# Attention with a routed low-rank expert layer, one core: banks, splits and sums dealt out anew

## The chip, the cores and the metric

The kernel runs on one core of one Trainium2 chip. The metric is the device time of one execution in microseconds (us), the median of the runs.

## The reference

x is 4 sequences of 1024 tokens with 512 features, 16 heads of 32, all in fp32.

```python
# B, S, D, H, HD = 4, 1024, 512, 16, 32;  E, R = 8, 64
xq, xk, xv = [(x @ w.T).reshape(B, S, H, HD) for w in (wq, wk, wv)]
scores = jnp.einsum('bqhd,bkhd->bhqk', xq, xk)
probs = jax.nn.softmax(scores, axis=-1)
att = jnp.einsum('bhqk,bkhd->bqhd', probs, xv).reshape(B, S, D) @ wo.T
x = layernorm(x + att)

logits = x @ Wr.T + br                       # 8 experts
p = jax.nn.softmax(logits, axis=-1)
idx, weight = jnp.argmax(p, axis=-1), jnp.max(p, axis=-1)
h = jnp.einsum('nd,erd->ner', x, A)
y = jnp.einsum('ner,eor->neo', h, Bw) / 64
x = layernorm(x + y[idx] * weight)           # the chosen expert of each token
```

## The kernel before

The work goes in 32 slots, one for each pair of heads of each sequence, eight to a sequence, and a slot has 32 halves. In every half TensorE makes one 128x512 piece of the scores (ScalarE takes its exponential into P) and one piece of the scores of a later slot for the row maxima (VectorE reduces it; these pieces take turns in three PSUM banks, mx). GpSimd sums the P tiles for the denominators, and TensorE multiplies P by V into the bank pv. Between these, a plan spreads the other pieces over the halves: projections of the next sequence (qk, v; x and the weights are split into a high and a low part, and a product is three fp32r matmuls), the output projection (o), and of the sequence before the expert layer (t1 and t2 transposes, lg logits, h and z products). All these pieces take turns in two banks, w. After the last slot a closing stretch does what is left of the last sequence. The order of each engine's instructions is fixed by the plan, so a piece whose bank or operand isn't free holds up all behind it on TensorE.

Of the kernel before, what the change touches and what calls it, by code (L numbers as in the profile page):

```python
# [6 lines left out]
def build_attention_lora_moe_block(nc, xT, x, wqT, wkT, wvT, woT, aT, bT, wrT, br, out):  # L7
# [43 lines left out]

    CHUNKS = {"qk": PASSES * KT, "v": PASSES * KT, "o": KT, "part": KT - 1, "h": KT, "z": KT, "t1": 1, "t2": 1, "lg": 1, "den": 1}
# [11 lines left out]
    def expert_pieces(b, fill):  # L64

        fill = list(fill)
        some = [len(fill) * (n + 1) // (KB + 2) - len(fill) * n // (KB + 2) for n in range(KB + 2)]

        def take(n):
            return [fill.pop(0) for _ in range(some[n])]  # L70

        at = KB * b
        pieces = [("t1", at)] + take(0) + [("lg", at), ("h", at), ("t1", at + 1)] + take(1) + [("t2", at)]
        for t in range(KB):
            if t + 1 < KB:
                pieces += [("lg", at + t + 1), ("h", at + t + 1)]
            pieces += ([("z", at + t)] if t + 1 < KB else [])
            if t + 2 < KB:
                pieces.append(("t1", at + t + 2))
            if t + 1 < KB:  # L80
                pieces.append(("t2", at + t + 1))
            pieces += take(t + 2)
        return pieces + fill + [("z", at + KB - 1)]
# [14 lines left out]

    PLAN, FROM, TO, SPLIT_AT = {}, {}, {}, {}
    for batch in range(B):  # L100
        at, final = PAIRS * batch, batch + 1 == B
        if batch == 0:
            for n in range(3):
                PLAN[at + n] = qks(0, 4 + 4 * n, 4)
            TO[at] = 24
            PLAN[at + 3], FROM[at + 3] = qks(1, 0, 2), 18
            PLAN[at + 4], PLAN[at + 5], PLAN[at + 6] = qks(1, 2, 5), qks(1, 7, 4), qks(1, 11, 4)
            PLAN[at + 7] = qks(1, 15, 1) + tiles("v", 1, 0, 4)
        else:
            PLAN[at] = tiles("v", batch, 4, 4) + tiles("o", batch - 1, 0, 2)  # L110
            PLAN[at + 1] = tiles("o", batch - 1, 2, 6)
            fill = qks(batch + 1, 0, 13) if not final else []
            for n, pieces in enumerate(spread(expert_pieces(batch - 1, fill), [1] * 5)):
                PLAN[at + 2 + n] = pieces
            PLAN[at + 7] = tiles("part", 0, 0, 6) if final else qks(batch + 1, 13, 3) + tiles("v", batch + 1, 0, 4)
        if not final:
            SPLIT_AT[batch + 1] = at + (1 if batch else 3)
# [7 lines left out]
    AT, ENDS = {}, {}  # L125
    ORDER = [piece for piece in OPENING if piece[0] != "max_t"]
    for s in range(SLOTS):
# [8 lines left out]
        ORDER += PLAN[s]  # L136
# [4 lines left out]
    for half in range(HALVES * SLOTS):  # L141
        s, h = divmod(half, HALVES)
        if s < 2:
            late = 3 * s
# [19 lines left out]
    ADDS_BEFORE = [sum(adds(q) for q in range(s)) for s in range(SLOTS + 1)]  # L164
# [13 lines left out]
    TURN, turn = {}, 0  # L178
    for g in range(MAXES):
        TURN[g], turn = turn, turn + 1  # L180
    TURN["max_t", 0], turn = turn, turn + 1
    for half in range(HALVES * SLOTS):
        s, h = divmod(half, HALVES)
        for g in ITEMS[half]:
            TURN[g], turn = turn, turn + 1
        if h == MAX_AT and s < LAST:
            TURN["max_t", s + 1], turn = turn, turn + 1
        if s and h == den_at(s):
            TURN["den", s - 1], turn = turn, turn + 1
    TURNS = turn  # L190
# [29 lines left out]
    with ctx:  # L220
# [12 lines left out]
        def sem(name):  # L233
# [25 lines left out]
        lsb, lmax, nlmax = sb("lsb", [128, E]), sb("lmax", [128, 1]), sb("nlmax", [128, 1])  # L259
        lexp, lsum, lrec = sb("lexp", [128, E]), sb("lsum", [128, 1]), sb("lrec", [128, 1])  # L260
        eq, eqm, gate = sb("eq", [128, E]), sb("eqm", [128, 1]), sb("gate", [128, E])
# [6 lines left out]
        x_hi, x_lo = sem("x_hi"), sem("x_lo")  # L268
# [12 lines left out]
        add_done, den_done = sem("add_done"), sem("den_done")  # L281
# [5 lines left out]
        lg_ready, lg_copied, h_ready = sem("lg_ready"), sem("lg_copied"), sem("h_ready")  # L287
        nlmax_done, lexp_done, gate_step, hm_done = sem("nlmax_done"), sem("lexp_done"), sem("gate_step"), sem("hm_done")
# [5 lines left out]
                    "t2": hmT_done, "lg": lg_copied}  # L294
        BANK, BEFORE = {}, {}
        for n, piece in enumerate(ORDER):
            BANK[piece], BEFORE[piece] = w[n % 2], ORDER[n - 2] if n > 1 else None
        ring = [w[len(ORDER) % 2], mx[0], mx[1], mx[2], sc[0], sc[1], w[1 - len(ORDER) % 2]]
# [41 lines left out]
        def adds_until(v):  # L340
            p, k = divmod(v, UNITS)
            return ADDS_BEFORE[p] + (k if k < 2 else k - 2) + 1

        CONSTS = 4 + 3 + E
# [4 lines left out]
        def _(sp):  # L349
# [88 lines left out]
            def load_max(q):  # L438
                sp.wait_ge(mx_done, TURN["max_t", q] + 1)
# [5 lines left out]
            def spread_den(s):  # L445

                sp.wait_ge(mx_done, TURN["den", s] + 1)
# [27 lines left out]
            load_first(1)  # L475
            for i in range(2):
                load_stack(1, i)
            load_raw(2, slice(256, D))
            load_max(0)
            for half in range(HALVES * SLOTS):  # L480
# [8 lines left out]
                for n in ends(half - 10, "z"):  # L489
# [11 lines left out]
                if SPLIT_AT.get(b + 1) == s and h in (3, 9):  # L501
                    sp.wait_ge(sc_ready, half)
                    load_x(b + 1, h // 9)
# [20 lines left out]
        def _(pool):  # L524
# [14 lines left out]
            def add(s, k):  # L539
                unit, i = UNITS * s + k, k % 2  # L540
                pool.wait_ge(exp_done, 2 * unit + 2)
# [9 lines left out]
                else:  # L551
                    pool.wait_ge(add_done, ADDS_BEFORE[s] + k - 3)
# [36 lines left out]

            added = deviations = 0  # L590
            for half in range(HALVES * SLOTS):
# [16 lines left out]
        def _(pe):  # L608
            def begin(piece, last):

# [64 lines left out]
            def lg(n, _, bank):  # L675
# [28 lines left out]
            def den(s, _, bank=None):  # L704
                if bank is None:
                    bank = mx[TURN["den", s] % NMX]
                    pe.wait_ge(mx_done, TURN["den", s] - NMX + 1)
                pe.wait_ge(add_done, ADDS_BEFORE[s + 1])
                for n in range(1 + tail(s)):
# [8 lines left out]
            def max_t(q):  # L718
                pe.wait_ge(comb_done, q + 1)
                turn = TURN["max_t", q]  # L720
                pe.wait_ge(mx_done, turn - NMX + 1)
                pe.transpose(mx[turn % NMX][0:2 * KB, 0:128], mm[:, :, :].rearrange("p i a -> p (i a)"), ident[:, :]).then_inc(mt_ready, 1)
# [3 lines left out]
            def max_item(g):  # L726
# [8 lines left out]
                if TURN[g] >= NMX:  # L735
                    pe.wait_ge(mx_done, TURN[g] - NMX + 1)
                pe.matmul(mx[TURN[g] % NMX][:, :], stack(q, i)[0:3 * HD, 1, 128 * qb:128 * qb + 128],  # L737
# [38 lines left out]
            for half in range(HALVES * SLOTS):  # L776
# [13 lines left out]
                if c == 1:  # L790
                    for kb in blocks(s, k):
                        out_block(s, kb)
                for kind, n, chunk in AT.get(half, ()):
# [5 lines left out]
            pe.wait_ge(mx_done, TURNS)  # L799
# [10 lines left out]
        def _(act):  # L810
# [18 lines left out]
            def exp(unit, c):  # L829
                if c == 0 and unit >= NP:  # L830
                    old, k = divmod(unit - NP, UNITS)
                    act.wait_ge(pv_done, (unit - NP) // 2 + 1)
                    if k < adds(old) + 2:
                        act.wait_ge(add_done, adds_until(unit - NP))
# [23 lines left out]
            def copy_max(q):  # L858
# [3 lines left out]
                act.activation(mrow[:, 0, :], mx[TURN["max_t", q] % NMX][0:2 * KB, 0:128], ACT.Copy).then_inc(mhi_done, 1)  # L862
# [7 lines left out]
            def copy_hmT(n, bank):  # L870
# [3 lines left out]
                act.activation(hmT[:, :], bank[:, :], ACT.Copy).then_inc(hmT_done, 1)  # L874

            def softmax_sum(n):
                act.wait_ge(nlmax_done, n + 1)
                act.activation(lexp[:, :], lsb[:, :], ACT.Exp, bias=nlmax[:, :], accum_out=lsum[:, :]).then_inc(lexp_done, 1)
# [24 lines left out]
            for n in range(2, 6):  # L903
                copy_v(n)
                slice_high(2 + n)
            copy_max(0)
            for n in range(6, KB):
                copy_v(n)
            for half in range(HALVES * SLOTS):
# [16 lines left out]
                b, m = s // PAIRS, half % HALVES - 10  # L926
                if SPLIT_AT.get(b + 1) == s and m >= 0 and m % 2 == 0 and m // 2 < 2 * KT:
                    x_high(b + 1, m // 2)
                for n in ends(half - 2, "lg"):
                    softmax_sum(n)  # L930
                for kind in ("o", "z"):
                    for late in (6, 7):
                        for n in ends(half - late, kind):
                            if n % 2:
                                layer_norm(kind, n - 7 + late)
            copy_out(LAST)
            for kind, n in CLOSING:
# [6 lines left out]
                elif kind == "lg":  # L944
                    softmax_sum(n)
# [9 lines left out]
        def _(dve):  # L955
            def max_item(g):
# [3 lines left out]
                dve.tensor_reduce(mxc[:, q % 2, at:at + 1], mx[TURN[g] % NMX][:, :], AX.X, ALU.max).then_inc(mx_done, 1)  # L960
                if m == MAXES - 1:
                    dve.wait_ge(mx_done, TURN[g] + 1)
# [5 lines left out]
            def max_lo(q):  # L968
                dve.wait_ge(mhi_done, q + 1)
                dve.tensor_tensor(mrow[:, 1, :], mx[TURN["max_t", q] % NMX][0:2 * KB, 0:128], mrow[:, 0, :].bitcast(f32),  # L970
                                  ALU.subtract).then_inc(mx_done, 1)

            def x_low(b, m):
# [3 lines left out]
                dve.tensor_tensor(xT_s[:, 1, kt, at], xT_f[:, 1, kt, at], xT_s[:, 0, kt, at].bitcast(f32), ALU.subtract).then_inc(x_lo, 1)  # L977

# [9 lines left out]
            def copy_den(s):  # L988
# [3 lines left out]
                dve.tensor_copy(den_s[:, :], mx[TURN["den", s] % NMX][:, :]).then_inc(mx_done, 1)  # L992
# [6 lines left out]
            def reciprocal(s):  # L999
# [3 lines left out]
                dve.reciprocal(spread_s[:, :], spread_s[:, :]).then_inc(rec_done, 1)  # L1003

# [38 lines left out]
            def add_experts(n, bank):  # L1043
                b, t = divmod(n, KB)
                dve.wait_ge(z_ready, n + 1)
                dve.tensor_tensor(res(b)[:, t, :], bank[:, :], res(b)[:, t, :], ALU.add).then_inc(z_added, 1)
# [3 lines left out]
            def largest_logit(n, bank):  # L1050
                at = 5 * n
# [137 lines left out]
```

## Time and profile before

| what | before |
|---|---|
| time, median of 3 runs (lowest to highest) | 1588.32 us (1582.56 to 1593.73) |
| the profiled execution's own time | 1584.57 us |
| its span | 1582.8 us |
| TensorE matmul busy | 1503.6 us (95%), mean granted clock 0.984 |
| VectorE busy | 1008.5 us (64%) |
| ScalarE busy | 780.5 us (49%) |
| GpSimd busy | 1159.1 us (73%) |
| chain that ended last | TensorE 81%, VectorE 9%, issue 3%, DMA 3%, GpSimd 2% |

The span is what the profiler saw from first to last instruction. Busy times are sums over all stretches, and matmuls are pipelined, so a busy TensorE isn't one at its peak. The chain is followed back from the last instruction to whatever released each step.

### The profile page before, as it was taken

The page shows a single profiled execution, that of the slowest core. Times are in us where ns is not written, and L with a number is a line of the kernel's source. Part 1 is how long each engine was busy: PE and PEld are TensorE (multiplying, and loading weights), DVE is VectorE, ACT ScalarE, POOL GpSimd, SP SyncE. Part 2 cuts the span into 40 slices and gives each one's busy share as a digit, 9 for nine tenths or more (in the row PEclk, how much of TensorE's full clock was granted, in tenths as well). Part 3 has the DMA queues.
Part 4 walks back from the last instruction along what each step waited for, and adds up shares of the span by engine and source line. Part 5 has one row for each costly group of instructions (what it writes and reads, how often), then busy time and mean ns, then how long its engine had stood idle before and what let it go on. Part 6 is the DMA issues. An engine that isn't in the chain of part 4 may idle for free.

```text
span 1582.8 us, 20393 instructions
## 1 busy us (share of the span) xinstructions
PE 1503.6 (95%) x6856; PEld 845.9 (53%) x6856; DVE 1008.5 (64%) x1764; ACT 780.5 (49%) x1421; POOL 1159.1 (73%) x644
## 2 busy tenths in 40 slices
PE   7699979999999999999998999999999999999998
PEld 5555546666545555556654555555665444453354
DVE  6657676665685767656568667665656777763443
ACT  3245545555454444455545454454554555554332
POOL 0257877999976768777888776778888888889601
PEclk9889989999999999999999999999999999999999
DMA  7244625554423223236342224143633212220001
GB/s 220 60 147 148 200 74 154 151 158 128 118 63 83 61 80 101 68 102 218 99 132 47 68 68 117 51 127 91 198 101 101 48 40 52 52 62 21 8 6 49
DMA packets 80215, 153.12 MB, mean 97 GB/s; under 512 B 19040, under 2 KB 26224, under 8 KB 79728
## 3 DMA queue, kind: packets, MB, share of 16 engines
q1 hardware_dynamic: 78720, 150.24, 33.0%
q8 instruction: 55, 0.90, 0.2%
q0 software_dynamic: 336, 1.07, 0.2%
q10 hardware_dynamic: 1056, 0.52, 0.1%
q14 instruction: 48, 0.39, 0.1%
HBM read 102.52 MB, written 48.49 MB: 95 GB/s over the span
## 4 chain that ended last, share of the span: by engine, by line
PE 81%; DVE 9%; issue 3%; DMA 3%; POOL 2%; SPq 1%; ACT 1%; POOLq 0%; ACTq 0%; DVEq 0%
PE w L621 16%; PE pv L759 14%; PE sc L747 13%; PE mx L737 13%; PE w L700 5%; PE w L687 5%; PE w L656 5%; DVE mxc L960 3%; PE mx L714 2%; DVE xT_s L977 1%; PE w L680 1%; PE w L664 1%; DMA r_f<-wkT 1%; DVE gate L1070 1%; PE mx L700 1%
## 5 line engine op out<-in xcount | busy, mean ns | idle before, releaser
L960 DVE TENSOR_REDUCE mxc<-mx 128x1 f32<-128x512 f32 x1024 | 683.3, 685 | 443.5 <-PE mx L737 441.4
L838 ACT ACTIVATE P<-sc 128x512 f32<-128x512 f32 x1024 | 600.5, 597 | 593.0 <-PE sc L747 574.8
L553 POOL TENSOR_TENSOR Psum<-Psum,P 128x1024 f32<-128x1024 f32 x296 | 701.2, 2397 | 51.0 <-ACT P L838 48.1
L747 PE MATMUL sc<-stack 98*128 98x512 f32 x1024 | 541.3, 531 | 6.7 <-ACT P L838 6.3
L737 PE MATMUL mx<-stack 96*128 96x512 f32 x1024 | 407.3, 403 | 17.8 <-DVE mxc L960 16.0
L747 PEld LDWEIGHTS sc<-stack 98*128 98x128 f32 x1024 | 194.5, 190 | 156.4 <-issue 77.2
L737 PEld LDWEIGHTS mx<-stack 96*128 96x128 f32 x1024 | 196.3, 192 | 127.6 <-issue 60.2
L759 PE MATMUL pv<-P,V 128*32 128x512 f32 x2048 | 262.8, 610 | 0.0
L550 POOL TENSOR_TENSOR Psum<-P 128x1024 f32<-128x1024 f32 x50 | 118.1, 2380 | 152.9 <-PE mx L714 116.0
L621 PE MATMUL w<-xT_s,wqk_s 128*128 128x512 f32 x624 | 199.4, 413 | 21.4 <-DVE xT_s L977 10.3
L621 PEld LDWEIGHTS w<-xT_s,wqk_s 128*128 128x128 f32 x624 | 116.1, 193 | 93.2 <-issue 63.2
L621 PE MATMUL w<-wide,xT_s 128*128 128x512 f32 x384 | 116.6, 405 | 4.2 <-ACT V L850 4.2
L553 POOL TENSOR_TENSOR xT_s_f<-xT_s_f,P 128x1024 f32<-128x1024 f32 x46 | 107.9, 2368 | 11.8 <-ACT P L838 11.2
L687 PE MATMUL w<-wide_f,yT 128*128 128x512 f32 x216 | 112.4, 608 | 0.0
L700 PE MATMUL w<-wide_f,hmT 128*128 128x512 f32 x208 | 108.4, 606 | 0.0
L759 PEld LDWEIGHTS pv<-P,V 128*32 128x32 f32 x2048 | 47.7, 109 | 112.0 <-issue 87.3
L656 PE MATMUL w<-wo_s,attT_f 128*128 128x512 f32 x196 | 103.4, 609 | 0.0
L621 PEld LDWEIGHTS w<-wide,xT_s 128*128 128x128 f32 x384 | 72.0, 192 | 35.8 <-issue 15.9
L585 POOL TENSOR_TENSOR attT_f<-pv_s,den_s 64x512 f32<-64x512 f32 x62 | 79.3, 1280 | 13.1 <-issue 4.9
L553 POOL TENSOR_TENSOR wo_s<-wo_s,P 128x1024 f32<-128x1024 f32 x32 | 77.9, 2468 | 2.1 <-ACT P L838 1.3
L562 POOL TENSOR_TENSOR ve<-mv,eps_s 128x2 f32<-128x2 f32 (+1 forms) x33 | 6.4, 195 | 91.2 <-DVE mv L1028 91.2
L687 PEld LDWEIGHTS w<-wide_f,yT 128*128 128x128 f32 x216 | 38.0, 189 | 37.6 <-issue 25.3
(130 smaller groups left out, 1112.6 us busy)
## 6 DMA issues: line engine op xcount, KB each, us to landing
stack<-qk_parts SPq DMA_DIRECT2D x186, 256.0 KB, 4.3
qk_parts<-split SPq DMA_DIRECT2D x64, 512.0 KB, 3.4
wqk_s<-wqk_parts SPq DMA_DIRECT2D x24, 512.0 KB, 4.8
xT_s_f<-xT SPq DMA_DIRECT2D x8, 1024.0 KB, 5.8
den_s<-den_parts SPq DMA_DIRECT2D x124, 64.0 KB, 2.1
r_f<-x SPq DMA_DIRECT2D x3, 2048.0 KB, 9.9
out<-r_f SPq DMA_DIRECT2D x12, 512.0 KB, 3.1
wide<-wv_parts SPq DMA_DIRECT2D x2, 2048.0 KB, 8.8
```

What stands on the lines that cost most here:

```text
L550: pool.tensor_tensor(sums(s)[:, i, :], P[:, (unit - 2) % NP, :], P[:, unit % NP, :], ALU.add).then_inc(add_done, 1)
L553: pool.tensor_tensor(sums(s)[:, i, :], sums(s)[:, i, :], P[:, unit % NP, :], ALU.add).then_inc(add_done, 1)
L585: pool.tensor_tensor(attT[64 * (p % 2):64 * (p % 2) + 64, p // 2, 512 * c:512 * c + 512], pv_s[64 * c:64 * c + 64, s % 2, :], den_s[64 * c ...
L621: return pe.matmul(bank[:, :], weights[i], moving[j], start=(c == 0), stop=(c == PASSES * KT - 1))
L656: done = pe.matmul(bank[:, :], attT[:, kt, 128 * t:128 * t + 128], wo_s[:, kt, :], start=(kt == 0 or only), stop=(kt == KT - 1))
L687: done = pe.matmul(bank[:, :], yT[:, 128 * kt:128 * kt + 128], a_s[:, kt, :], start=(kt == 0), stop=(kt == KT - 1))
L700: done = pe.matmul(bank[:, :], hmT[:, 128 * kt:128 * kt + 128], b_s[:, kt, :], start=(kt == 0), stop=(kt == KT - 1))
L737: pe.matmul(mx[TURN[g] % NMX][:, :], stack(q, i)[0:3 * HD, 1, 128 * qb:128 * qb + 128], stack(q, i)[0:3 * HD, 0, 512 * c:512 * c + 512], s ...
L747: pe.matmul(sc[c][:, :], stack(s, i)[0:KS, 0, 128 * kb:128 * kb + 128], stack(s, i)[0:KS, 1, 512 * c:512 * c + 512], start=True, stop=True ...
L759: done = pe.matmul(pv[at:at + HD, :], V[:, kb, HD * head:HD * head + HD], P[:, (UNITS * s + 2 * kb + i) % NP, 512 * c:512 * c + 512], star ...
L838: act.activation(P[:, unit % NP, 512 * c:512 * c + 512], sc[c][:, :], ACT.Exp).then_inc(exp_done, 1)
L960: dve.tensor_reduce(mxc[:, q % 2, at:at + 1], mx[TURN[g] % NMX][:, :], AX.X, ALU.max).then_inc(mx_done, 1)
```

## The change

- x of sequence 1 is split in slot 3, one tile a half, VectorE reading x from PSUM, where TensorE has passed it (`xi`, an identity matmul, 8 tiles). x of sequences 2 and 3 is split in slots 9 and 17, one tile every four halves, and the low part is GpSimd's.
- The plan of the first sequence has one qk piece in slot 3, four in each of slots 4 to 6, three and one v in slot 7, and seven v in slot 8; the output projection then begins in slot 9.
- The pieces t1, t2 and lg (and xi) take turns with the maxima in the three banks mx, and no longer in w.
- P times V is done two blocks of keys at a time everywhere; before, slots 2 to 6 of the sequences 1 to 3 did one block at a time.
- The bias of the logits is added by a matmul of one row, and the gate is worked out from the logits in PSUM. The mask needs no scale; 1/64 is applied by the copy of hmT and the inverse of the sum of exponentials where z is added.
- In the last slot VectorE takes every second of the sums of P.
- In the opening, slices 4 to 7 of the weights are split ahead of the first slot, and the stack of slot 1 is loaded ahead of the last raw weights. Layer norms and stores of the expert layer come four halves later.

```diff
+    SHORT = ("t1", "t2", "lg", "xi")
...
-        pieces = [("t1", at)] + take(0) + [("lg", at), ("h", at), ("t1", at + 1)] + take(1) + [("t2", at)]
+        pieces = [("t1", at)] + take(0) + [("lg", at), ("h", at), ("t1", at + 1)] + take(1)
         for t in range(KB):
...
+            pieces += ([("z", at + t - 1)] if t else []) + [("t2", at + t)]
+            pieces += ([("lg", at + t + 1)] if t + 1 < KB else []) + take(t + 2)
+            pieces += ([("h", at + t + 1)] if t + 1 < KB else []) + ([("t1", at + t + 2)] if t + 2 < KB else [])
...
-            PLAN[at + 3], FROM[at + 3] = qks(1, 0, 2), 18
-            PLAN[at + 4], PLAN[at + 5], PLAN[at + 6] = qks(1, 2, 5), qks(1, 7, 4), qks(1, 11, 4)
-            PLAN[at + 7] = qks(1, 15, 1) + tiles("v", 1, 0, 4)
+            PLAN[at + 3], FROM[at + 3] = qks(1, 0, 1), 18
+            for n in range(3):
+                PLAN[at + 4 + n] = qks(1, 1 + 4 * n, 4)
+            PLAN[at + 7] = qks(1, 13, 3) + tiles("v", 1, 0, 1)
         else:
...
+            whole = 1 if batch == 1 else 4
+            outputs = tiles("o", batch - 1, 0, KB)
+            first = 0 if batch == 1 else 2
+            PLAN[at] = tiles("v", batch, whole, KB - whole) + outputs[:first]
+            PLAN[at + 1] = outputs[first:6 + first]
...
+    LOAD_X, X_HIGH, X_PASS, X_LOW = {}, {}, {}, {}
+    for batch in range(1, B):
+        at = HALVES * (PAIRS * (batch - 1) + (3 if batch == 1 else 1))
+        for c in range(2):
+            LOAD_X[at + ((1, 9) if batch == 1 else (3, 9))[c]] = batch, c
+        for m in range(2 * KT):
+            place = at + (10 + m + 3 * (m // KT) if batch == 1 else 9 + 4 * m)
+            X_HIGH[place - (batch == 1)] = X_LOW[place + 1] = batch, m
+            if batch == 1:
+                X_PASS[place] = batch, m
...
-            late = 3 * s
+            late = 5 * s
...
-        if s >= PAIRS and 2 <= s % PAIRS < PAIRS - 1:
-            return ((k - 3) // 2,) if k % 2 and k >= 3 else ()
         return ((k - 5) // 2, (k - 3) // 2) if k % 4 == 1 and k >= 5 else ()
...
         def add(s, k):
...
-                if h % 2 and 2 <= h // 2 < adds(s) + 2:
+                if h % 2 and 2 <= h // 2 < adds(s) + 2 and (s < LAST or h % 4 == 1):
                     add(s, h // 2)
                     added += 1
+                if half in X_LOW and X_LOW[half][0] > 1:
+                    x_low(*X_LOW[half])
...
+            def take_turn(what):
+
+                turn = TURN[what]
+                if turn >= NMX:
+                    old, n = TURNS[turn - NMX]
+                    if old in SHORT:
+                        pe.wait_ge(FREED_BY[old], n + 1)
+                    else:
+                        pe.wait_ge(mx_done, FREES[old, n])
+                return BANK[what]
...
-                    done = pe.matmul(bank[:, 0:E], yT[:, 128 * kt:128 * kt + 128], wr_s[:, kt, :], start=(kt == 0), stop=(kt == KT - 1))
-                done.then_inc(lg_ready, 1)
+                    pe.matmul(bank[:, 0:E], yT[:, 128 * kt:128 * kt + 128], wr_s[:, kt, :], start=(kt == 0), stop=False)
+                pe.matmul(bank[:, 0:E], one_row[:, :], br_s[0:1, :], start=False, stop=True).then_inc(lg_ready, 1)
...
+            def xi(b, m):
+                c, kt = divmod(m, KT)
+                bank = take_turn(("xi", 2 * KT * b + m))
+                pe.wait_ge(x_loaded[c], 16 * (b + 1))
+                pe.matmul(bank[:, :], ident[:, :], xT_f[:, 1, kt, 512 * c:512 * c + 512], start=True, stop=True).then_inc(xi_ready, 1)
...
+            def x_low_passed(b, m):
...
+                dve.tensor_tensor(xT_s[:, 1, kt, at], BANK["xi", n][:, :], xT_s[:, 0, kt, at].bitcast(f32), ALU.subtract).then_inc(x_lo, 1)
...
+            def last_add(k):
...
+                    dve.tensor_tensor(sums(LAST)[:, 1, :], sums(LAST)[:, 1, :], P[:, unit % NP, :], ALU.add).then_inc(last_added, 1)
...
             def largest_logit(n, bank):
...
-                dve.tensor_tensor(lsb[:, :], bank[:, 0:E], br_s[:, :], ALU.add).then_inc(lg_copied, 1)
...
+                dve.scalar_tensor_tensor(out=eq[:, :], in0=bank[:, 0:E], scalar=lmax[:, :], in1=rank[:, :],
+                                         op0=ALU.is_ge, op1=ALU.mult).then_inc(eq_done, 1)
+                dve.wait_ge(eq_done, n + 1)
+                dve.tensor_reduce(eqm[:, :], eq[:, :], AX.X, ALU.max).then_inc(eqm_done, 1)
...
-                dve.tensor_scalar(gate[:, :], eq[:, :], eqm[:, :], lrec[:, :], ALU.is_equal,
-                                  ALU.mult).then_inc(gate_step, 1)
...
-                                         in0=bank[:, :].rearrange("p (e r) -> p e r", e=E), scalar=SCALING,
-                                         in1=gate[:, :].unsqueeze(2).to_broadcast([128, E, R]),
-                                         op0=ALU.mult, op1=ALU.mult).then_inc(hm_done, 1)
+                                         in0=eq[:, :].unsqueeze(2).to_broadcast([128, E, R]), scalar=eqm[:, :],
+                                         in1=bank[:, :].rearrange("p (e r) -> p e r", e=E),
+                                         op0=ALU.is_equal, op1=ALU.mult).then_inc(hm_done, 1)
...
+            for j in range(4, SLICES):
+                slice_low(j)
             for half in range(HALVES * SLOTS):
...
-                if s == 0 and h in (2, 4, 6, 8):
-                    slice_low(3 + h // 2)
```

## Rows read from the trace of the kernel before

**Rows 1.** Timeline of TensorE, a light slot: start us, us, what, idle before.

```profile
556.68 0.65 PE L694 MATMUL w<-ident,hm 128*128 128x128 f32 x4 [0.94 <-DVE r_f L1046]
...
559.82 1.06 PE L759 MATMUL pv<-P,V 128*32 128x512 f32 x8
...
569.93 0.95 PE L680 MATMUL w<-wr_s,yT 128*128 128x8 f32 x8
```

**Rows 2.** The chain that ended last: start us, us, what.

```profile
740.43 1.85 PE pv L759 x16
...
1568.12 3.43 PE w L700 x8
```

**Rows 3.** Busy time by stage: slot 3, slot 9, the last slot.

```profile
192.00:240.00 48.00, 39.23 (x179) 20.03 (x175) 33.82 (x47) 23.85 (x44) 34.91 (x15) 0.86 0.38 108
...
432.00:480.00 48.00, 44.91 (x176) 20.82 (x175) 39.58 (x63) 26.03 (x46) 36.56 (x26) 0.96 0.24 70
...
1440.00:1488.00 48.00, 44.32 (x178) 17.83 (x182) 7.05 (x14) 22.67 (x40) 42.56 (x23) 0.93 0.06 18
```

The columns of rows 3 are the stretch, its length, the busy us (and instructions) of TensorE matmul, TensorE weight load, VectorE, ScalarE and GpSimd, then the granted clock, the DMA share and GB/s.

More of the change, by code:

```diff
@@ L95, in spread @@
         return out
-    PLAN, FROM, TO, SPLIT_AT = {}, {}, {}, {}
+    PLAN, FROM, TO = {}, {}, {}
     for batch in range(B):
@@ L135, in build_attention_lora_moe_block @@
             spent += cost(kind)
-        ORDER += PLAN[s]
+        ORDER += [piece for piece in PLAN[s] if piece[0] not in SHORT]
     ITEMS, made = {}, MAXES
@@ L162, in adds @@
         return UNITS - 2 - 2 * tail(s)
-    ADDS_BEFORE = [sum(adds(q) for q in range(s)) for s in range(SLOTS + 1)]
+    ADDS_BEFORE = [sum(adds(q) // (1 + (q == LAST)) for q in range(s)) for s in range(SLOTS + 1)]
     def den_at(s):
@@ L171, in blocks, with next_turn @@
     def blocks(s, k):
-        if s >= PAIRS and 2 <= s % PAIRS < PAIRS - 1:
-            return ((k - 3) // 2,) if k % 2 and k >= 3 else ()
         return ((k - 5) // 2, (k - 3) // 2) if k % 4 == 1 and k >= 5 else ()
-    TURN, turn = {}, 0
+    TURNS, TURN, FREES, frees = [], {}, {}, 0
+    def next_turn(what):
+        TURN[what], FREES[what] = len(TURNS), frees + (what[0] not in SHORT)
+        TURNS.append(what)
+        return FREES[what]
     for g in range(MAXES):
-        TURN[g], turn = turn, turn + 1
-    TURN["max_t", 0], turn = turn, turn + 1
+        frees = next_turn(("max", g))
+    frees = next_turn(("max_t", 0))
     for half in range(HALVES * SLOTS):
@@ L184, in build_attention_lora_moe_block @@
         for g in ITEMS[half]:
-            TURN[g], turn = turn, turn + 1
+            frees = next_turn(("max", g))
         if h == MAX_AT and s < LAST:
-            TURN["max_t", s + 1], turn = turn, turn + 1
+            frees = next_turn(("max_t", s + 1))
         if s and h == den_at(s):
-            TURN["den", s - 1], turn = turn, turn + 1
-    TURNS = turn
+            frees = next_turn(("den", s - 1))
+        if half in X_PASS:
+            batch, m = X_PASS[half]
+            frees = next_turn(("xi", 2 * KT * batch + m))
+        for kind, n, _ in AT.get(half, ()):
+            if kind in SHORT:
+                frees = next_turn((kind, n))
     FIRST = KB * (B - 1)
@@ L258, in build_attention_lora_moe_block @@
         ve, nmean, rstd, nmr = sb("ve", [128, 2]), sb("nmean", [128, 2]), sb("rstd", [128, KB]), sb("nmr", [128, KB])
-        lsb, lmax, nlmax = sb("lsb", [128, E]), sb("lmax", [128, 1]), sb("nlmax", [128, 1])
-        lexp, lsum, lrec = sb("lexp", [128, E]), sb("lsum", [128, 1]), sb("lrec", [128, 1])
-        eq, eqm, gate = sb("eq", [128, E]), sb("eqm", [128, 1]), sb("gate", [128, E])
+        lmax, nlmax, one_row = sb("lmax", [128, 1]), sb("nlmax", [128, 1]), sb("one_row", [1, 128])
+        lexp, lsum, lrec = sb("lexp", [128, E]), sb("lsum", [128, 2]), sb("lrec", [128, 4])
+        eq, eqm = sb("eq", [128, E]), sb("eqm", [128, 1])
         sc, mx, w = [ps(f"sc{i}") for i in range(2)], [ps(f"mx{i}") for i in range(NMX)], [ps(f"w{i}") for i in range(2)]
@@ L286, in build_attention_lora_moe_block @@
         y_done, t1_ready, yT_done = sem("y_done"), sem("t1_ready"), sem("yT_done")
-        lg_ready, lg_copied, h_ready = sem("lg_ready"), sem("lg_copied"), sem("h_ready")
-        nlmax_done, lexp_done, gate_step, hm_done = sem("nlmax_done"), sem("lexp_done"), sem("gate_step"), sem("hm_done")
+        lg_ready, eq_done, h_ready = sem("lg_ready"), sem("eq_done"), sem("h_ready")
+        lmax_done, lexp_done, eqm_done, lrec_done, hm_done = (sem(n) for n in ("lmax_done", "lexp_done", "eqm_done", "lrec_done", "hm_done"))
         t2_ready, hmT_done, z_ready, z_added = sem("t2_ready"), sem("hmT_done"), sem("z_ready"), sem("z_added")
@@ L297, in build_attention_lora_moe_block @@
             BANK[piece], BEFORE[piece] = w[n % 2], ORDER[n - 2] if n > 1 else None
+        for turn, piece in enumerate(TURNS):
+            BANK[piece] = mx[turn % NMX]
         ring = [w[len(ORDER) % 2], mx[0], mx[1], mx[2], sc[0], sc[1], w[1 - len(ORDER) % 2]]
@@ L338, in norm_half, with summed @@
             return HALVES * (s + 2) + 4 if s and s % PAIRS == 0 else den_half(s) + 8
-        def adds_until(v):
+        def summed(v):
             p, k = divmod(v, UNITS)
-            return ADDS_BEFORE[p] + (k if k < 2 else k - 2) + 1
-        CONSTS = 4 + 3 + E
+            if p == LAST:
+                return (add_done, last_added)[k % 2], (ADDS_BEFORE[p] if k % 2 == 0 else 0) + max(k // 2, 1)
+            return add_done, ADDS_BEFORE[p] + (k if k < 2 else k - 2) + 1
+        CONSTS = 4 + 4 + E
         block = ctx.enter_context(nc.Block())
@@ L488, in _ @@
                         load_weights(n // 2 + 2)
-                for n in ends(half - 10, "z"):
+                for n in ends(half - 14, "z"):
                     if n % 2:
@@ L500, in _ @@
                     store_wv()
-                if SPLIT_AT.get(b + 1) == s and h in (3, 9):
+                if half in LOAD_X:
                     sp.wait_ge(sc_ready, half)
-                    load_x(b + 1, h // 9)
+                    load_x(*LOAD_X[half])
                 if h == 2 and p == 1 and b + 1 == B:
@@ L588, in normalise, with x_low @@
                 pool.wait_ge(norm_done, 2 * s + 2)
+            def x_low(b, m):
+                c, kt = divmod(m, KT)
+                at = slice(512 * c, 512 * c + 512)
+                pool.wait_ge(x_hi, 2 * KT * b + m + 1)
+                pool.tensor_tensor(xT_s[:, 1, kt, at], xT_f[:, 1, kt, at], xT_s[:, 0, kt, at].bitcast(f32), ALU.subtract).then_inc(x_lo, 1)
             added = deviations = 0
@@ L608, in _ @@
         def _(pe):
+            def take_turn(what):
[7 more added lines that the diff above has]
+                return BANK[what]
             def begin(piece, last):
+                if not last and piece[0] in SHORT:
+                    return take_turn(piece)
                 late = BEFORE["last", piece] if last else BEFORE[piece]
@@ L705, in den @@
                 if bank is None:
-                    bank = mx[TURN["den", s] % NMX]
-                    pe.wait_ge(mx_done, TURN["den", s] - NMX + 1)
+                    bank = take_turn(("den", s))
                 pe.wait_ge(add_done, ADDS_BEFORE[s + 1])
+                if s == LAST:
+                    pe.wait_ge(last_added, adds(s) // 2)
                 for n in range(1 + tail(s)):
@@ L719, in max_t @@
                 pe.wait_ge(comb_done, q + 1)
-                turn = TURN["max_t", q]
-                pe.wait_ge(mx_done, turn - NMX + 1)
-                pe.transpose(mx[turn % NMX][0:2 * KB, 0:128], mm[:, :, :].rearrange("p i a -> p (i a)"), ident[:, :]).then_inc(mt_ready, 1)
+                bank = take_turn(("max_t", q))
+                pe.transpose(bank[0:2 * KB, 0:128], mm[:, :, :].rearrange("p i a -> p (i a)"), ident[:, :]).then_inc(mt_ready, 1)
+            def xi(b, m):
+                c, kt = divmod(m, KT)
+                bank = take_turn(("xi", 2 * KT * b + m))
+                pe.wait_ge(x_loaded[c], 16 * (b + 1))
+                pe.matmul(bank[:, :], ident[:, :], xT_f[:, 1, kt, 512 * c:512 * c + 512], start=True, stop=True).then_inc(xi_ready, 1)
             KIND = {"qk": qk, "v": v, "o": o, "part": part, "t1": t1, "lg": lg, "h": h, "t2": t2, "z": z, "den": den}
@@ L734, in max_item @@
                     pe.wait_ge((loaded0[q % 3], loaded1[q % 2])[i], 48 * (q // (3, 2)[i] + 1))
-                if TURN[g] >= NMX:
-                    pe.wait_ge(mx_done, TURN[g] - NMX + 1)
-                pe.matmul(mx[TURN[g] % NMX][:, :], stack(q, i)[0:3 * HD, 1, 128 * qb:128 * qb + 128],
+                bank = take_turn(("max", g))
+                pe.matmul(bank[:, :], stack(q, i)[0:3 * HD, 1, 128 * qb:128 * qb + 128],
                           stack(q, i)[0:3 * HD, 0, 512 * c:512 * c + 512], start=True, stop=True).then_inc(mx_ready, 1)
@@ L792, in _ @@
                         out_block(s, kb)
+                if half in X_PASS:
+                    xi(*X_PASS[half])
                 for kind, n, chunk in AT.get(half, ()):
@@ L873, in copy_hmT, with softmax_sum @@
                     act.wait_ge(z_ready, n)
[L874 to L878, printed above, removed]
+                act.activation(hmT[:, :], bank[:, :], ACT.Copy, scale=SCALING).then_inc(hmT_done, 1)
+            def softmax_sum(n, bank):
+                act.wait_ge(eq_done, n + 1)
+                if n > 1:
+                    act.wait_ge(lrec_done, n - 1)
+                act.activation(lexp[:, :], bank[:, 0:E], ACT.Exp, bias=nlmax[:, :], accum_out=lsum[:, n % 2:n % 2 + 1]).then_inc(lexp_done, 1)
             def layer_norm(kind, n):
@@ L904, in _ @@
                 copy_v(n)
-                slice_high(2 + n)
+            slice_high(4)
             copy_max(0)
-            for n in range(6, KB):
-                copy_v(n)
+            slice_high(5)
+            copy_v(6)
+            slice_high(6)
+            copy_v(7)
+            slice_high(7)
             for half in range(HALVES * SLOTS):
@@ L925, in _ @@
                         copy_hmT(n, BANK[kind, n])
-                b, m = s // PAIRS, half % HALVES - 10
-                if SPLIT_AT.get(b + 1) == s and m >= 0 and m % 2 == 0 and m // 2 < 2 * KT:
-                    x_high(b + 1, m // 2)
+                if half in X_HIGH:
+                    x_high(*X_HIGH[half])
                 for n in ends(half - 2, "lg"):
[L930 to L933, printed above, removed]
+                    softmax_sum(n, BANK["lg", n])
+                for kind, late in (("o", 7), ("z", 11)):
+                    for m in range(2):
+                        for n in ends(half - late + m, kind):
                             if n % 2:
-                                layer_norm(kind, n - 7 + late)
+                                layer_norm(kind, n - m)
             copy_out(LAST)
@@ L944, in _ @@
                 elif kind == "lg":
-                    softmax_sum(n)
+                    softmax_sum(n, BANK["last", (kind, n)])
                 elif kind == "t2":
@@ L1003, in reciprocal @@
                 dve.reciprocal(spread_s[:, :], spread_s[:, :]).then_inc(rec_done, 1)
+            def last_add(k):
+                unit = UNITS * LAST + k
+                before = [q for q in range(LAST) if second(q) == second(LAST)]
+                dve.wait_ge(exp_done, 2 * unit + 2)
+                if k == 3:
+                    dve.wait_ge(den_done, before[-1] + 1)
+                    dve.tensor_tensor(sums(LAST)[:, 1, :], P[:, (unit - 2) % NP, :], P[:, unit % NP, :], ALU.add).then_inc(last_added, 1)
+                else:
+                    dve.wait_ge(last_added, k // 2 - 1)
+                    dve.tensor_tensor(sums(LAST)[:, 1, :], sums(LAST)[:, 1, :], P[:, unit % NP, :], ALU.add).then_inc(last_added, 1)
             def last_normalise(c, bank):
@@ L1045, in add_experts @@
                 dve.wait_ge(z_ready, n + 1)
-                dve.tensor_tensor(res(b)[:, t, :], bank[:, :], res(b)[:, t, :], ALU.add).then_inc(z_added, 1)
+                dve.wait_ge(lrec_done, n + 1)
+                dve.scalar_tensor_tensor(out=res(b)[:, t, :], in0=bank[:, :], scalar=lrec[:, n % 4:n % 4 + 1], in1=res(b)[:, t, :],
+                                         op0=ALU.mult, op1=ALU.add).then_inc(z_added, 1)
                 dve.wait_ge(z_added, n + 1)
@@ L1120, in _ @@
                     copy_den(s - 1)
-                b, m = s // PAIRS, h - 11
-                if SPLIT_AT.get(b + 1) == s and m >= 0 and m % 2 == 0 and m // 2 < 2 * KT:
-                    x_low(b + 1, m // 2)
+                if half in X_LOW and X_LOW[half][0] == 1:
+                    x_low_passed(*X_LOW[half])
                 for kind, n in ENDS.get(half - 1, ()):
@@ L1138, in _ @@
                 for n in ends(half - 3, "lg"):
-                    gates(n)
+                    inverse_sum(n)
                 if s and h == den_at(s) + 3:
                     reciprocal(s - 1)
+                if s == LAST and h % 4 == 3 and 3 <= h // 2 < adds(s) + 2:
+                    last_add(h // 2)
             for t in ends(HALVES * SLOTS - 1, "part"):
@@ L1155, in _ @@
                 elif kind == "h":
-                    gates(n)
+                    inverse_sum(n)
                     masked(n, bank)
```

77 lines of the change are left out of this document (34 added, 43 removed).

## The prediction

> TensorE bounds the kernel: its matmuls are busy 95% of the span, so the change pays where it takes work or idle time from TensorE.
>
> P times V by twos: eight matmuls took 1.06 us and sixteen 1.85 [rows 1, 2], so a pair saves about 0.27 us. Fifteen slots with four pairs each make 60 pairs: 16 us.
>
> Slot 3: TensorE stood still for 8.8 of 48 us, and a clock of 0.86 cost up to 6.7 more [rows 3]. Faster splits should remove most of it, 12 us. The slots 9 and 17 lost 3.1 us idle and some 1.9 to the clock each [rows 3]; with GpSimd doing the low parts I count 7 us together, since GpSimd is then nearly full. A transpose t2 waited 0.94 us for the bank that z held [rows 1]; if half of the 24 outside the closing do, the new banks give 11 us. The last slot, with GpSimd busy 42.6 of 48 us and a clock of 0.93, gives 5 [rows 3]. The gate's shorter chain on VectorE may give 3, the opening nothing.
>
> Added: eight identity matmuls at 0.43 us, 3.4 us [rows 2]; 32 bias matmuls at 0.12, 3.8 us [rows 1]; and stalls of the maxima behind logits that hold a bank until ScalarE's exponential, 32 at perhaps 0.3 us, 10 us. The work moved between slots is only moved.
>
> The sum is 54 us gained and 17 added: 37 us less, 1551 us.
>
> The strongest way to a slower kernel: a logit tile that keeps one of three banks for some three halves stops TensorE for 1.5 us each time, 48 us in all, and GpSimd's splits hold back P for 5 us in each of two slots, which with 7 us of added matmuls outweighs the 54 us and ends near 1599 us.
>
> I predict 1551 us, between 1532 and 1574, with chances of 0.88 for faster by over 1%, 0.08 for within 1%, and 0.04 for slower by over 1%.

## The result and the profile after

| what | before | after |
|---|---|---|
| median of 4 runs (lowest to highest) | 1585.44 us (1582.53 to 1593.73) | 1547.72 us (1545.63 to 1550.41) |
| ratio, 95% interval | | 0.9755 (0.9712 to 0.9798) |
| span of the profiled execution | 1582.8 us | 1548.6 us |
| TensorE busy, mean granted clock | 1503.6 us, 0.984 | 1497.6 us, 0.987 |
| VectorE busy | 1008.5 us | 928.6 us |
| GpSimd busy | 1159.1 us | 1159.3 us |
| chain that ended last | TensorE 81%, VectorE 9% | TensorE 89%, VectorE 4% |

The kernel became 2.45% faster, some 38 us. (One line of the description of the change stands the wrong way round: in the changed kernel the last raw weights are loaded ahead of the stack of slot 1, and not behind it. The run of the whole opening below has the right order.)

Where the time went is best seen by slots. Each has a first score matmul, and the differences of these starts in the timelines of TensorE give the length of each stretch. The last column is a run told of below, the changed kernel with one pair of loads issued later.

| stretch | before, us | after, us | after, A and B later, us |
|---|---|---|---|
| up to the start of slot 1 | 110.1 | 94.5 | 93.9 |
| slots 1 to 3 | 125.8 | 119.4 | 119.3 |
| slots 4 to 9 | 244.2 | 247.5 | 236.4 |
| slots 10 to 16 | 330.7 | 331.6 | 331.6 |
| slots 17 to 24 | 382.0 | 368.1 | 368.1 |
| slots 25 to 30 | 250.9 | 252.6 | 251.1 |
| slot 31 and the closing | 139.1 | 135.0 | 136.1 |

One qk piece (2.8 us) moved out of the second stretch into the third, and two o pieces (6.9 us) out of the third into the fourth.

The rows of TensorE's timeline in a light slot that answer to [rows 1]. A t2 (L743) no longer waits. P V comes with sixteen matmuls (L813), one start of 1.92 us and not two of 1.06. The one-row bias matmul (L730) stands behind the logits (L729), and it costs 0.31 us until the next start. The counts are of instructions, and a matmul in plain fp32 is two of them (one in fp32r is one): the logits' four matmuls stand as x8, the one bias matmul as x2:

```profile
559.85 0.60 PE L743 MATMUL mx<-ident,hm 128*128 128x128 f32 x4
...
560.80 1.06 PE L729 MATMUL mx<-wr_s,yT 128*128 128x8 f32 x8
561.79 0.38 PE L730 MATMUL mx<-br_s,one_row 1*128 1x8 f32 x2
562.10 0.50 PE L801 MATMUL sc<-stack 98*128 98x512 f32 x1
...
566.29 1.92 PE L813 MATMUL pv<-P,V 128*32 128x512 f32 x16
568.15 0.96 PE L670 MATMUL w<-xT_s,wqk_s 128*128 128x512 f32 x3
```

The chain that ended last, for [rows 2]; the pieces themselves are as long as before:

```profile
744.03 1.85 PE pv L813 x16
...
1533.94 3.43 PE w L749 x8
```

The same two for one holds for the identity matmul `xi`, eight of which are now in slot 3. From the chain there, one of them:

```profile
184.70 0.86 PE mx L777 x2
```

Busy time by stage, for [rows 3], here by whole slots of the changed kernel: slot 3, slot 8, slot 9, slot 17, and slot 31 up to its denominators. The columns are those of rows 3:

```profile
174.10:213.80 39.70, 37.56 (x174) 18.19 (x173) 27.02 (x45) 23.34 (x44) 34.02 (x16) 1.00 0.40 114
359.70:413.90 54.20, 44.23 (x221) 29.38 (x221) 23.33 (x36) 23.65 (x42) 44.64 (x20) 0.96 0.31 84
413.90:461.30 47.40, 47.39 (x184) 24.07 (x185) 28.60 (x52) 24.75 (x44) 34.28 (x25) 0.94 0.26 72
792.90:838.10 45.20, 45.20 (x188) 22.73 (x186) 30.48 (x59) 26.31 (x47) 39.35 (x31) 1.00 0.32 88
1413.60:1452.00 38.40, 38.40 (x168) 15.60 (x171) 17.71 (x19) 21.09 (x38) 29.36 (x16) 1.00 0.06 22
```

The same slots of the kernel before, where slot 3 took 47.20 us at a clock of 0.86, slot 17 took 51.30 us, and slot 31 to its denominators 43.80 us:

```profile
188.70:235.90 47.20, 38.21 (x170) 18.73 (x169) 33.26 (x47) 23.60 (x45) 38.21 (x16) 0.86 0.37 107
...
810.80:862.10 51.30, 48.26 (x188) 22.74 (x186) 42.06 (x66) 27.80 (x49) 39.62 (x27) 0.97 0.29 78
1443.70:1487.50 43.80, 40.12 (x162) 16.20 (x162) 5.56 (x12) 20.39 (x36) 38.86 (x22) 0.92 0.06 19
```

Slot 8 is the odd one, 54.20 us with TensorE busy for 44.23. The whole timeline at its end shows SyncE's queue and the first score of slot 9, which waited 9.97 us for the maxima:

```profile
403.97 0.40 SPq L430 DMA_DIRECT2D wide_f<-aT  x1
404.41 0.51 SPq L430 DMA_DIRECT2D wide_f<-bT  x1
404.96 2.75 SPq L469 DMA_DIRECT2D stack<-mrow  x4
...
413.91 0.80 PE L801 MATMUL sc<-stack 98*128 98x512 f32 x1 [9.97 <-DMA stack<-mrow]
```

### The profile page after: what moved, and what is told of

The parts are those of the page before. It is cut to its first block, busy times and chain, and to the rows that moved or that the text cites. A ratio compares the mean times of both kernels' runs of the same rounds, so it can differ in the third digit from the quotient of the medians.

```text
span 1548.6 us, 20627 instructions
## 1 busy us (share of the span) xinstructions
PE 1497.6 (97%) x6936; PEld 869.7 (56%) x6936; DVE 928.6 (60%) x1691; ACT 776.4 (50%) x1421; POOL 1159.3 (75%) x654
## 4 chain that ended last, share of the span: by engine, by line
PE 89%; DVE 4%; issue 2%; DMA 2%; ACT 1%; POOL 1%; SPq 0%; POOLq 0%; ACTq 0%
PE w L670 16%; PE sc L801 15%; PE pv L813 15%; PE mx L791 15%; PE w L749 6%; PE w L736 6%; PE w L705 6%; PE mx L764 2%; DVE mxc L1020 2%; PE mx L729 1%; PE w L713 1%; PE mx L749 1%; DMA xT_s_f<-xT 1%; PE mx L721 1%; DMA stack<-mrow 1%
## 5 line engine op out<-in xcount | busy, mean ns | idle before, releaser
L801 PEld LDWEIGHTS sc<-stack 98*128 98x128 f32 x1024 | 194.6, 190 | 149.7 <-issue 82.7
L791 PEld LDWEIGHTS mx<-stack 96*128 96x128 f32 x1024 | 196.1, 192 | 119.3 <-issue 68.0
L813 PE MATMUL pv<-P,V 128*32 128x512 f32 x2048 | 250.3, 607 | 0.0
L813 PEld LDWEIGHTS pv<-P,V 128*32 128x32 f32 x2048 | 53.9, 110 | 124.5 <-issue 96.4
L581 POOL TENSOR_TENSOR xT_s_f<-xT_s_f,P 128x1024 f32<-128x1024 f32 x41 | 98.1, 2412 | 12.1 <-ACT P L894 11.6
```

The source lines that it names most:

```text
L581: pool.tensor_tensor(sums(s)[:, i, :], sums(s)[:, i, :], P[:, unit % NP, :], ALU.add).then_inc(add_done, 1)
L791: pe.matmul(bank[:, :], stack(q, i)[0:3 * HD, 1, 128 * qb:128 * qb + 128], stack(q, i)[0:3 * HD, 0, 512 * c:512 * c + 512], start=True, st ...
L801: pe.matmul(sc[c][:, :], stack(s, i)[0:KS, 0, 128 * kb:128 * kb + 128], stack(s, i)[0:KS, 1, 512 * c:512 * c + 512], start=True, stop=True ...
L813: done = pe.matmul(pv[at:at + HD, :], V[:, kb, HD * head:HD * head + HD], P[:, (UNITS * s + 2 * kb + i) % NP, 512 * c:512 * c + 512], star ...
```

## What held VectorE before

Two places in the traces show what held VectorE. The first is in slot 0; the second, the small gate operations, is told below with the run of P V by twos alone. In slot 0 VectorE subtracts a weight slice from its high part, both in SBUF, while GpSimd's first additions run end to end. Timeline of VectorE, then of GpSimd:

```profile
69.27 1.28 DVE L960 TENSOR_REDUCE mxc<-mx 128x1 f32<-128x512 f32 x2
70.47 7.74 DVE L982 TENSOR_TENSOR r<-r_f,attT 128x512 fp32r<-128x512 f32 x1
78.14 0.68 DVE L996 TENSOR_TENSOR split<-w,split 128x512 fp32r<-128x512 f32 x1
```

```profile
70.69 4.67 POOL L550 TENSOR_TENSOR Psum<-P 128x1024 f32<-128x1024 f32 x2
75.33 2.33 POOL L553 TENSOR_TENSOR Psum<-Psum,P 128x1024 f32<-128x1024 f32 x1
```

The same subtraction took 0.68 us at 66.20 and 68.67 us, before those additions. This one lasted 7.74 us and ended 0.5 us after the third addition. The Trainium skill has the rule on the page "SBUF — State Buffer", section "SBUF: two separate sides": VectorE and GpSimd share one pair of ports as an exclusive lock, and of a VectorE instruction with two SBUF inputs and a GpSimd instruction that reads SBUF the one that starts first keeps the pair for its whole length, while the other waits. By that rule, the trace agrees on the cause, but not in all of it: the subtraction's record starts at 70.47 us, 0.2 us ahead of the first addition's, and it still ended behind three additions and not behind one.

## Experiments

### The slices ahead of slot 0

The kernel before with this alone:

```diff
-                slice_high(2 + n)
-            copy_max(0)
-            for n in range(6, KB):
-                copy_v(n)
+            slice_high(4)
+            copy_max(0)
+            slice_high(5)
+            copy_v(6)
+            slice_high(6)
+            copy_v(7)
+            slice_high(7)
...
+            for j in range(4, SLICES):
+                slice_low(j)
             for half in range(HALVES * SLOTS):
...
-                if s == 0 and h in (2, 4, 6, 8):
-                    slice_low(3 + h // 2)
```

> The kernel before, with only this changed: the high and low parts of the weight slices 4 to 7 are made ahead of the first slot, the low parts before VectorE's first maximum of slot 0, and no longer in the halves 2, 4, 6 and 8 of slot 0 among GpSimd's additions. Theory: in the kernel before one of these subtractions, both of whose operands are in SBUF, lasted 7.66 us in the chain (the others 0.68), while GpSimd's additions ran end to end; TensorE stood still for 7.14 us at that point and had a clock of 0.80 to 0.86 around it. Freed of that, the kernel takes 7 to 10 us less, about 1577, and slot 0 takes 38 to 40 us in place of 47.0. Rival: the subtraction was long since the low part came late from the load of the last raw weights; then moving it ahead makes VectorE wait for that load before the first maximum, and slot 0 is as long as before, the time within 2 us.

Measured: ratio 0.9901 (0.9881 to 0.9922), 1572.93 us beside 1589.40 for the kernel before; 1 - 0.9901 of 1585 us is 15.7 us, with an interval of 12 to 19. That is more than the 7 to 10 us expected. Slot 0 took 37.7 us in place of 47.0, as the theory had it. No such subtraction lasts over 0.7 us now, and the rival, a loss ahead of slot 0, is refuted: slot 0 began at 56.5 us and not at 63.1. That earlier start I had not expected. The timeline of ScalarE before shows it: a slice's high part stood ahead of the copies of V and waited for the raw weights, and TensorE then waited 4.2 us for a bank of w. By the two starts, 6.6 us of the gain lie ahead of slot 0 and 9.3 us in it.

```profile
47.83 0.63 ACT L823 ACTIVATE attT<-r_f 128x512 fp32r<-128x512 f32 x1 [12.88 <-DMA r_f<-wkT]
```

VectorE's timeline in this run, where the subtractions of two SBUF inputs take 0.69 us, each ahead of GpSimd's first addition at 64.23 us:

```profile
55.05 0.69 DVE L985 TENSOR_TENSOR r<-r_f,attT 128x512 fp32r<-128x512 f32 x1 [2.23 <-ACT attT L823]
57.84 0.69 DVE L985 TENSOR_TENSOR r<-r_f,attT 128x512 fp32r<-128x512 f32 x1 [2.11 <-ACT attT L823]
58.45 3.84 DVE L963 TENSOR_REDUCE mxc<-mx 128x1 f32<-128x512 f32 x6
```

### The whole opening

As above, and with

```diff
-            late = 3 * s
+            late = 5 * s
...
             load_first(1)
+            load_raw(2, slice(256, D))
             for i in range(2):
                 load_stack(1, i)
-            load_raw(2, slice(256, D))
```

> The kernel before, with the whole change of the opening and nothing else: the slices as in the run slices_alone, the last raw weights loaded ahead of the stack of slot 1, and the maxima of slot 1 begun later. Theory: the 15.6 us by which slot 1 begins earlier in the trace after (94.5 us against 110.1) are the opening's own, so the kernel takes about 15 us less, near 1570, and slot 1 begins at 94 to 96 us. Of that the load order gives some 6, as the last raw weights arrive before ScalarE needs them. Rival: the gain needs the rest of the change, or is lost again by the slots 1 to 3, where GpSimd and the splits set the pace: slot 4 then begins no more than 5 us earlier than before (235.9) and the time falls by less than 5.

Measured: ratio 0.9902 (0.9880 to 0.9923), 1572.66 us, the same as with the slices alone. Slot 1 began at 91.0 us and slot 4 at 219.2, against 94.2 and 219.7 with the slices alone. The theory holds in its sum and falls in its parts: the load order and the later maxima gave nothing that lasts past slot 3. The gain doesn't need the rest of the change.

### P V by twos, alone

The kernel before with this alone:

```diff
-        if s >= PAIRS and 2 <= s % PAIRS < PAIRS - 1:
-            return ((k - 3) // 2,) if k % 2 and k >= 3 else ()
         return ((k - 5) // 2, (k - 3) // 2) if k % 4 == 1 and k >= 5 else ()
```

> The kernel before, with P times V two blocks of keys at a time everywhere and nothing else. The prediction's theory: a pair of blocks costs 0.27 us less than two single ones, 16 us over 60 pairs, near 1569 us. Rival, from the steps of TensorE in the slots 18 to 22 of both traces: sixteen matmuls take 1.86 us where two times eight took 1.94, and one turn from a maximum to P V less saves 0.09, so 0.17 us a pair and 10 us in all, near 1575 us. A second rival: the slots are held by the splits and the waits for banks, so that less than 4 us comes out.

Measured: ratio 1.0000 (0.9986 to 1.0014), 1589.73 us beside 1589.40, the time of the second rival. Yet TensorE's busy time fell from 1503.6 to 1493.4 us, and slots without waits became shorter: slot 11 took 46.7 us for 48.1, slot 14 took 45.2 for 46.6, 0.35 us a pair. Waits took it back. By the lists of waits TensorE's matmuls for the maxima stood 16.0 us for VectorE's reductions before, and 25.8 us here:

```profile
PE mx L735 <- DVE mxc L958: 25.8, 16, 7.2
```

In the kernel before the same line had 16.0 us, 12 times. Six waits that it lacks stand here between 581 and 635 us and between 964 and 1017 us, 7.8 us in all, and each comes right behind two small operations on VectorE, `eq` and `gate`. One of the six in the timelines of this run, GpSimd first, then VectorE, then TensorE. VectorE's `eq`, 128x8 elements with two inputs in SBUF, ends as GpSimd's first addition does (half of 4.67 us after 576.28), and `gate` ends with the second. The next maximum is reduced only then, and TensorE stands for 1.59 us:

```profile
576.28 4.67 POOL L551 TENSOR_TENSOR Psum<-Psum,P 128x1024 f32<-128x1024 f32 x2 [0.72 <-ACT P L836]
```

```profile
576.52 2.15 DVE L1063 SCALAR_TENSOR_TENSOR eq<-lsb,lmax,rank 128x8 f32<-128x8 f32 x1
578.70 0.16 DVE L1066 TENSOR_REDUCE eqm<-eq 128x1 f32<-128x8 f32 x1
578.90 2.08 DVE L1068 TENSOR_SCALAR gate<-eq,eqm,lrec 128x8 f32<-128x8 f32 x1
580.89 1.87 DVE L958 TENSOR_REDUCE mxc<-mx 128x1 f32<-128x512 f32 x3
```

```profile
581.62 0.51 PE L735 MATMUL mx<-stack 96*128 96x512 f32 x1 [1.59 <-DVE mxc L958]
```

### P V by ones, in the changed kernel

```diff
     def blocks(s, k):
 
+        if s >= PAIRS and 2 <= s % PAIRS < PAIRS - 1:
+            return ((k - 3) // 2,) if k % 2 and k >= 3 else ()
         return ((k - 5) // 2, (k - 3) // 2) if k % 4 == 1 and k >= 5 else ()
```

> The changed kernel, with P times V one block of keys at a time again in the slots 2 to 6 of the sequences 1 to 3. Theory: doing it by twos alone moved nothing (ratio 1.000), as TensorE then waits longer for maxima that VectorE holds behind its small gate operations; with these read from PSUM the saving of some 0.35 us a pair comes through, so putting the single blocks back costs 15 to 21 us, to about 1566. Rival: by twos is worth nothing with or without the other parts; then the kernel stays at 1548, within 4 us. A run between, near 1555, would say that only a part comes through.

Measured: ratio to the kernel before 0.9854 (0.9832 to 0.9877), 1563.11 us, where the changed kernel has 0.9755: 15.7 us lost by putting the single blocks back. The two ratios have intervals of their own, so the loss is known as 8 to 23 us. The slots 11, 13 and 22, without idle time either way, took 49.6, 47.4 and 47.2 us against 48.4, 46.1 and 45.9. That is 1.2 to 1.3 us for the four pairs of a slot, near the 0.35 us a pair of the run before. So by twos is worth nothing alone and some 16 us with the rest of the change. In the changed kernel `eq` reads the logits in PSUM, and there is no `gate` behind it. The list of groups by shape (busy us, mean ns of one, idle before) has 226 ns for it on the mean of 27, where it was 905 before, with GpSimd as busy as ever; the sum of z, with one tensor and a scalar in SBUF, isn't held either:

```profile
L1129 DVE SCALAR_TENSOR_TENSOR r_f<-w,lrec,r_f 128x512 f32<-128x512 f32 x24 | 17.8, 742 | 4.9 <-PE w L749 4.9
...
L1144 DVE SCALAR_TENSOR_TENSOR eq<-mx,lmax,rank 128x8 f32<-128x8 f32 x27 | 6.1, 226 | 1.0
```

That it is the gates, and not the banks or the splits, that let the saving through was not run by itself; the traces of the six waits above speak for it.

### The short pieces back in w

```diff
-    SHORT = ("t1", "t2", "lg", "xi")
+    SHORT = ("xi",)
```

> The changed kernel, with t1, t2 and lg back in the two banks w; only xi stays among the maxima's banks. The order of the pieces stays that of the changed kernel, and a logit tile still holds its bank until ScalarE's exponential. Theory: t1 and t2 again wait for the bank of the o or z before them, 0.94 us at the worst, and TensorE's step for a tile's t1 goes from 0.4 back to 0.9 us, so the kernel takes 10 to 18 us more, near 1561, with idle rows of t2 behind the sums of o and z. Rival: the banks of the maxima lose as much by the short pieces as w gains, and the kernel stays within 4 us of 1548.

Measured: ratio 0.9855 (0.9841 to 0.9870), 1562.29 us: 15.8 us more than the changed kernel (by the intervals 9 to 23), the theory. The waits came back, though not at t2: the order of the pieces is the new one, and it is the logits that wait for the sum of z, and z that waits for the mask of h. From this run's list of waits:

```profile
PE w L749 <- DVE hm L1160: 6.5, 10, 1.0
...
PE w L729 <- DVE r_f L1129: 5.6, 9, 1.4
```

The rival holds in one place. The slots 28 and 29 took 82.7 us in the kernel before, 90.1 us in the changed one and 82.1 us here, so the shared banks cost some 8 us there. In the changed kernel two logit pieces waited 1.65 and 1.39 us for a bank that VectorE was still reducing for the maxima, and the granted clock of the two slots was 0.92. In the two other runs with the shared banks they took 89.8 us (the single blocks put back) and 87.3 us (A and B later, told below). The rows are of the kernel before, the changed kernel and this run:

```profile
1323.50:1406.20 82.70, 81.72 (x382) 41.00 (x379) 57.12 (x106) 42.73 (x82) 73.64 (x38) 1.00 0.24 56
```

```profile
1286.70:1376.80 90.10, 86.55 (x388) 47.20 (x386) 52.69 (x101) 43.69 (x85) 75.29 (x38) 0.92 0.23 54
```

```profile
1303.40:1385.50 82.10, 80.82 (x388) 43.45 (x386) 52.35 (x101) 43.52 (x85) 74.12 (x38) 1.00 0.24 59
```

### A and B loaded behind the maxima

The changed kernel with

```diff
-                if h == 24 and p == 0 and b:
+                if h == (28 if b == 1 else 24) and p == 0 and b:
                     load_ab(b)
```

> The changed kernel, with the loads of A and B for sequence 0 issued at half 28 of slot 8 and no longer at half 24, so behind the load of the maxima of slot 9. Theory: in the changed kernel SyncE waits at half 24 for the last v of sequence 1, which now ends with slot 8, and the maxima's load stands behind that wait and 2 MB of transfers; TensorE waits 9.97 us at the start of slot 9, with a clock of 0.89 around it. Behind the maxima's load the loads of A and B cost nothing: slots 8 and 9 together take 89 to 92 us in place of 101.6, and the kernel about 11 us less than the changed one, near 1537. Rival: slot 8 itself is held by GpSimd or the seven v, and the wait only hides that; then the wait moves to another place and the two slots together stay over 97 us, the kernel at 1544 or more.

Measured: ratio to the kernel before 0.9684 (0.9661 to 0.9707), 1537.97 us: 11.3 us less than the changed kernel. The intervals leave 4 to 19 us for it; the traces put it closer, as slots 8 and 9 took 91.2 us together in place of 101.6. The theory holds. SyncE's queue in this run has the maxima's load 7 us ahead of A's, and no score waits for it:

```profile
396.65 2.75 SPq L469 DMA_DIRECT2D stack<-mrow  x4
403.92 0.40 SPq L430 DMA_DIRECT2D wide_f<-aT  x1
404.36 0.51 SPq L430 DMA_DIRECT2D wide_f<-bT  x1
```

## Why the forecast of 1551 us was near, with several of its steps wrong

The kernel takes 1547.72 us, ratio 0.9755, and the forecast was 1551 us. The main cause of the outcome is that TensorE, busy 95% of the span before, loses less to three things, each worth some 16 us: the opening's weight splits (15.7 us when made alone, by the interval 12 to 19), P times V by twos (15.7 us lost when undone in the changed kernel, by the intervals 8 to 23) and the own banks of the short pieces (15.8 us lost when undone, 9 to 23). Together they are 47 us; faster splits of x and the shorter last slot add more, and a new stall of some 11 us, the bias matmuls and the identity matmuls take a part back. The parts were measured in different kernels and needn't add up: taken with the sizes below they give some 47 us where 38 were measured, and no run says where the other 9 went. That the forecast's total came near is in good part luck: an unforeseen gain of 15.7 us stood against an unforeseen loss of 11.3 and two kinds of added matmuls that were priced at half or less.

- **The opening, forecast at nothing, gave 15.7 us.** This step failed. Before, a subtraction of two SBUF operands on VectorE lasted 7.74 us in place of 0.68 while three additions ran on GpSimd, and TensorE stood 7.14 us for the maxima behind it. Besides, ScalarE waited 12.88 us for raw weights ahead of two copies that free TensorE's banks. Moving the splits of the slices 4 to 7 ahead of the first slot, and nothing else, gave the ratio 0.9901: slot 0 began 6.6 us earlier and was 9.3 us shorter. The order of the loads and the later maxima added nothing (0.9902 with all of it). In the kernel before the subtraction is a row of 7.66 us in the chain that ended last, and the forecast passed over it.
- **P V by twos, forecast at 16 us as a term that stands by itself.** The total was right within the interval, the independence wrong. Alone it left the time at the ratio 1.0000. Slots without waits took 1.4 us less, but TensorE's waits for the row maxima rose from 16.0 to 25.8 us: at the new waits VectorE's small gate operations, 128x8 elements, had been held, as one of 2.15 and one of 2.08 us, while GpSimd added. With the whole change in place, undoing the twos cost 15.7 us. The forecast's 3 us for a shorter gate chain were counted as a side gain; the traces point to the shorter chain as what the 16 us need, though no run changed it alone. The working of the 0.27 us a pair was off too: it took 1.06 us from the timeline and 1.85 us from the chain. The timeline alone has 2 x 1.06 less 1.92, 0.20 us, and the slots without waits became 0.35 us a pair shorter.
- **The stall that wasn't foreseen, some 11 us.** "The work moved between slots is only moved" failed. Seven v pieces now fill slot 8 to its end. SyncE waits for the last of them before it loads A and B, and the load of the next maxima stands behind both in the same queue. TensorE stood 9.97 us at slot 9. With A and B issued behind the maxima's load the kernel took 1537.97 us, and the slots 8 and 9 were 10.4 us shorter.
- **The banks, forecast at 11 us, gave 15.8 us net.** The mechanism was right: pieces waited for a bank that VectorE or ScalarE had still to free. Of it the forecast saw only t2, 12 times; the list of waits before has nine of a t2 (7.0 us in all), and for the same two banks 2.8 us of logits and 3.7 us of projections, 13.5 us together. With the short pieces back in the two banks such waits were 17.6 us.
- **The stalls of the maxima behind logits, forecast at 10 us, were 1.9 us** of TensorE's matmul idle time in the list of waits, as ScalarE's exponential frees the bank soon enough. So the way to a slower kernel that the forecast gave, 48 us of such stalls, did not come. The shared banks cost in the other direction: in the slots 28 and 29 two logit pieces waited 1.65 and 1.39 us for the maxima, and the two slots took 90.1 us at a granted clock of 0.92, where they had taken 82.7 us at 1.00 before and took 82.1 us at 1.00 with the short pieces back.
- **The bias matmuls, forecast at 3.8 us,** cost 0.31 us each until the next start and not 0.12, so an estimated 10 us over 32 tiles. The term was mis-sized: 0.12 us is one of the eight instructions of the logits' four matmuls, and each bias matmul is two instructions.
- **The identity matmuls, forecast at 3.4 us,** were mis-sized in the same way: 0.43 us is one of eight instructions, and each of the eight matmuls is two, 0.86 us in the chain for the pair, so an estimated 6.9 us.
- **The splits of x.** Slot 3 fell from 47.2 to 39.8 us. Of that 2.8 is a qk piece that went elsewhere, and the slot now holds the 6.9 us of identity matmuls, so by the same estimate the faster splits themselves gave 11.5 us, where 12 were forecast. Its clock rose from 0.86 to 1.00. Slot 17 fell from 51.3 to 45.2 us, and slot 9 from 51.1 to 45.9 once the stall was gone; that is 11 us where 7 were forecast. GpSimd wasn't too full: it was busy 39.4 of 45.2 us.
- **The last slot, forecast at 5 us,** took 5.4 us less up to its denominators (43.8 to 38.4), with the clock at 1.00 for 0.92.

## What to carry to other kernels

Ask of every small VectorE instruction beside a steady stream of GpSimd work where its inputs lie: here an operation of 128x8 elements took 226 ns on the mean with one of its two tensors in PSUM, and 905 ns with both in SBUF. A saving on the busiest engine comes out only if what releases that engine keeps up: P times V by twos showed nothing alone and was worth some 16 us beside the other parts. Before a row with a count is divided to price one matmul, ask how many instructions of the count one matmul makes: in plain fp32 it was two here. And when pieces move between stages, look at the queue that waits for the last of them, and at what stands behind that wait.

## What the runs showed of the hardware that wasn't expected

- One VectorE subtraction waited out three GpSimd additions that ran back to back, 7.74 us, while instructions of 128x8 elements got in between two additions, after 2.15 and 2.08 us.
- The `gate` operation has one tensor input in SBUF and two per-partition scalars, and was held all the same, for 2.08 us. The operations that took its place, with the other tensor in PSUM, weren't: 0.74 us for 128x512 elements with one tensor and a per-partition scalar in SBUF.
- A matmul of one row and eight columns (two instructions) moved the next start by 0.31 us, no less than a logit matmul of 128 rows (also two instructions, at 0.12 us each): the small number of rows saved nothing.
